# Latent heads spread 5, 5, 5, 1 over four second products, attention result in the normed input's room, tiles turned in halves into single PSUM banks

## The edit

The latent heads are spread over all four second products, 5, 5, 5 and 1 instead of 6, 5 and 5. The attention result oA moves from the heads' room (ML) to that of the normed input (A), which is free only after the last first product; the residual tiles ye take the place in ML, and now wait for the last head. A tile is turned as two halves of four 128-column products, each into one PSUM bank and from any of the eight, where it was one group of eight into two neighbouring banks. The waits of loads change: the decoder weights wait for normed tile 3 instead of 6, the local attention's weights for the norm maximum of block 1 instead of tile 13, and the x loads rank ahead of the constants. The scheduler's cost of a product with fewer than 230 columns, some ranks, the banks of the last second product and two orders (`behind`) change too.

```diff
--- before.py
+++ after.py
@@ -19,7 +19,7 @@
 TAIL = HID - 21 * 128
 MLA_SCALE = 1.0 / float(np.sqrt(96.0))
 BIG = 3.3895e38
-GROUPS = {(0, 0): (0, 6), (0, 1): (6, 11), (1, 0): (11, 16)}
+GROUPS = {(0, 0): (0, 5), (0, 1): (5, 10), (1, 0): (10, 15), (1, 1): (15, 16)}
 HALVES = [(0, 0), (0, 1), (1, 0), (1, 1)]
 NC = 2 + 2 * 68
 
@@ -291,11 +291,13 @@
 FIN = [t for i in range(7) for t in (8 + i, i)] + [7, 15]
 
 BY_PE = 16
+
+PACE = 3
 EVERY = [0, 1, 2, 3, 4, 5, 6, 7]
 
 
 def mm_cost(cols, n=1):
-    return n * max(cols, 110) / 512 * 0.2155 + 0.015
+    return n * max(cols, 230) / 512 * 0.2155 + 0.015
 
 
 def act_cost(cols):
@@ -334,15 +336,15 @@
 
     for t in range(16):
         r = (t // 4) * 11 + (t % 4) * 2.5
-        add("sp", "ldx", t, cost=0.4, rank=r - 30, mb=0.5)
+        add("sp", "ldx", t, cost=0.4, rank=r - 60, mb=0.5)
         add("dve", "st0", t, cost=1.6, rank=r - 22)
         add("act", "rs0", t, cost=0.5, rank=r - 21)
         add("dve", "nmr", t, cost=0.2, rank=r + 5)
         add("dve", "xb", t, cost=0.85, rank=r - 20)
         if t < BY_PE:
-            add("pe", "tp", t, cost=mm_cost(128, 8), rank=r - 20, gets=(("tp", t), 2, [0, 2, 4, 6]))
-            add("act", "te", t, 0, cost=0.6, rank=r - 20, frees=[("tp", t)])
-            add("dve", "te", t, 1, cost=0.7, rank=r - 20, frees=[("tp", t)])
+            for hf in range(2):
+                add("pe", "tp", t, hf, cost=0.36, rank=r - 5, gets=(("tp", t, hf), 1, EVERY))
+                add("dve" if hf else "act", "te", t, hf, cost=0.7 if hf else 0.6, rank=r - 20, frees=[("tp", t, hf)])
         else:
             add("sp", "tr0", t, cost=1.3, rank=r - 31, mb=0.5)
     for b in range(4):
@@ -358,7 +360,7 @@
             add("pe", "qcp", b, m, cost=mm_cost(512, 8), rank=r + 4 + m, gets=(("qcp", b, m), 1, EVERY))
             add("act" if m % 2 else "dve", "qce", b, m, cost=0.7, rank=r + 4 + m, frees=[("qcp", b, m)])
     for b in range(4):
-        r = 28.0 + b * 32.0
+        r = 22.0 + b * 32.0
         for key in ("k", "q"):
             for m in range(4):
                 rr = r + (0 if key == "k" else 6) + m
@@ -461,7 +463,7 @@
             wb = [6, 7] if b < 3 else EVERY
             if l == 0:
                 add("act", "yx", t, cost=1.0, rank=rr - 6)
-            add("sp", "ldy", l, t, cost=0.4, rank=rr - 10, mb=0.5)
+            add("sp", "ldy", l, t, cost=0.4, rank=rr - 10, mb=0.5, behind=[("nmx", 3, "k")] if l == 0 else ())
             for hf in range(2):
                 add("pe", "wo", l, t, hf, cost=mm_cost(512, 4), rank=rr, gets=(("wo", l, t, hf), 1, wb))
                 add("dve", "ya", l, t, hf, cost=0.75, rank=rr, frees=[("wo", l, t, hf)])
@@ -508,10 +510,10 @@
                     add("act", "ge", l, hh, m, sp, cost=0.7, rank=rr + sp * 3, frees=[("aa", l, hh, m, sp)])
                     add("dve", "md", l, hh, m, sp, cost=0.75, rank=rr + sp * 3, frees=[("aa", l, hh, m, sp)])
         w = r + 158.0
-        wide = [6, 7] if (l, hh) in GROUPS else EVERY
         for tt in range(8):
             t = hh * 8 + tt
-            rr = w + tt * 17 if (l, hh) != (1, 1) else w + (tt * 9.4 if tt < 3 else 20 * tt - 22)
+            wide = EVERY if (l, hh) == (1, 1) and tt >= 4 else [6, 7]
+            rr = w + tt * 17 if (l, hh) != (1, 1) else w + (tt * 9.4 if tt < 4 else 23.2 * (tt - 4) + 65)
             add("sp", "ldy1", l, t, cost=0.4, rank=rr - 12, mb=0.5)
             for hf in range(2):
                 for i, (m0, m1) in enumerate(W2_PARTS):
@@ -559,10 +561,10 @@
     for t in range(8):
         add("sp", "ldy2", t, cost=0.4, rank=w + 8 * t, mb=0.5)
     for t in FIN:
-        rr = w + 38 + 6.6 * FIN.index(t)
+        rr = w + 63 + 5.8 * FIN.index(t)
         add("sp", "ldxo", t, cost=0.4, rank=rr - 20, mb=0.5)
         for hf in range(2):
-            add("act", "si", t, hf, cost=0.7, rank=rr - 4)
+            add("act", "si", t, hf, cost=0.7, rank=rr - 4, behind=[("ml", 15, 3)])
         for hf in range(2):
             add("pe", "fo", t, hf, cost=mm_cost(512, 8), rank=rr + 2, gets=(("fo", t, hf), 1, EVERY))
             add("dve", "fm", t, hf, cost=0.75, rank=rr + 2, frees=[("fo", t, hf)])
@@ -697,9 +699,9 @@
             f[name] = rm.put(f"{name}{l}", n, dt, rows)
         FF.append(f)
     rm = Room(at["ML"], at["GE"])
-    oA, xo = rm.put("oA", 8 * T, BF16), rm.put("xo", 2048, F32)
+    ye, xo = rm.put("ye", 8192, F32), rm.put("xo", 2048, F32)
     xp = nc.alloc_sbuf_tensor_at("xp", [128, 2048], F32, offset=at["W1"] + 16384)
-    ye = nc.alloc_sbuf_tensor_at("ye", [128, 8192], F32, offset=at["A"])
+    oA = nc.alloc_sbuf_tensor_at("oA", [128, 8 * T], BF16, offset=at["A"])
     yz = nc.alloc_sbuf_tensor_at("yz", [128, 4096], F32, offset=at["YR"])
     wO = nc.alloc_sbuf_tensor_at("wO_sb", [128, 8192], BF16, offset=at["W1"])
     P = nc.alloc_psum_tensor("P", [128, 4096], F32)
@@ -778,14 +780,14 @@
             return P[:, o:o + n]
 
         if kind == "tp":
-            t, = key
+            t, hf = key
             L.wait_ge("xb", t)
             L.wait_ge("ceye")
-            L.take(("tp", t))
-            for c in range(8):
-                i_ = e.matmul(bank(("tp", t), 128, c * 128), xb[:, (t % 2) * 1024 + c * 128:(t % 2) * 1024 + c * 128 + 128],
-                              eye[:, :], start=True, stop=True)
-            i_.then_inc(*L.sig("tp", t))
+            L.take(("tp", t, hf))
+            for c in range(4):
+                o = (t % 2) * 1024 + hf * 512 + c * 128
+                i_ = e.matmul(bank(("tp", t, hf), 128, c * 128), xb[:, o:o + 128], eye[:, :], start=True, stop=True)
+            i_.then_inc(*L.sig("tp", t, hf))
         elif kind == "kvc":
             b, m = key
             L.wait_ge("ldw", "kv")
@@ -1066,7 +1068,8 @@
             L.wait_ge("rs0", t)
             if t >= 2:
                 if t - 2 < BY_PE:
-                    L.wait_ge("tp", t - 2)
+                    L.wait_ge("tp", t - 2, 0)
+                    L.wait_ge("tp", t - 2, 1)
                 else:
                     L.wait_ge("tr0", t - 2)
             e.tensor_scalar(out=xb[:, (t % 2) * 1024:(t % 2) * 1024 + 1024], in0=xs[:, (t % 3) * 1024:(t % 3) * 1024 + 1024],
@@ -1089,11 +1092,11 @@
                                    in1=kvr[:, :], op0=ALU.mult, op1=ALU.mult).then_inc(*L.sig("kvn", b, m))
         elif kind == "te":
             t, hf = key
-            L.wait_ge("tp", t)
+            L.wait_ge("tp", t, hf)
             if t == 0:
                 L.wait_ge("zero")
             e.tensor_copy(out=vap(HT[0], 4 * hf * HC + 16 + t * 128, [(HC, 4), (1, 128)]),
-                   in_=vap(P, L.bank(("tp", t)) * 512 + hf * 512, [(128, 4), (1, 128)])).then_inc(*L.sig("te", t, hf))
+                   in_=vap(P, L.bank(("tp", t, hf)) * 512, [(128, 4), (1, 128)])).then_inc(*L.sig("te", t, hf))
         elif kind == "qce":
             b, m = key
             L.wait_ge("qcp", b, m)
@@ -1578,7 +1581,7 @@
             k, = key
             i = ("kv", "q", "krope", "kdec", "vdec", "qrope", "qdec").index(k)
             if k not in ("kv", "q"):
-                L.wait_ge("xb", 6)
+                L.wait_ge("xb", PACE)
             for o in range(0, fw[k].shape[1], 1024):
                 e.dma_start(out=fw[k][:, o:o + 1024], in_=W[k][:, o:o + 1024]).then_inc(*L.dma(f"D_fw{i}", "ldw", k))
         elif kind == "rt":
@@ -1616,7 +1619,7 @@
                 L.wait_ge("aa", 0, 1, 21, 1)
                 L.wait_ge("md", 0, 1, 21, 1)
             else:
-                L.wait_ge("xb", 13)
+                L.wait_ge("nmx", 1, "k")
                 L.wait_ge("stb2")
             for o in range(0, 12288, 1536):
                 e.dma_start(out=AT[l]["wqkv"][:, o:o + 1536], in_=w_qkv[l, :, o:o + 1536]).then_inc(*L.dma("D_wqkv", "ldqkv", l))
@@ -1888,18 +1891,18 @@
                         ).then_inc(*L.dma(f"D_oS{n}", "sto", h, qb))
         elif kind == "ldo":
             c, = key
-            for h in range(16):
+            for h in (2 * c, 2 * c + 1):
                 for qb in range(4):
-                    if h * 4 + qb >= 62 or h // 2 == c:
-                        L.wait_ge("sto", h, qb)
-            L.wait_ge("mp", 15, 3, LAST_J[3])
-            L.wait_ge("aa", 1, 1, 2 * c + 3, 1)
+                    L.wait_ge("sto", h, qb)
+            L.wait_ge("aa", 1, 1, 21, 1)
+            L.wait_ge("gg", 1, 1, 20, 1)
             e.dma_start(out=oA[:, c * T:(c + 1) * T], in_=o_h[c * 128:c * 128 + 128, :]).then_inc(*L.dma("D_oA", "oin"))
         elif kind == "ldy2":
             t, = key
-            L.wait_ge("aa", 1, 1, 21, 1)
-            L.wait_ge("gg", 1, 1, 20, 1)
-            L.wait_ge("w2", 1, 8 + t // 2, 1)
+            L.wait_ge("mp", 15, 3, LAST_J[3])
+            L.wait_ge("sto", 15, 2)
+            L.wait_ge("sto", 15, 3)
+            L.wait_ge("w2", 1, 9 + t // 2, 1)
             L.wait_ge("sty2", 1, t)
             e.dma_start(out=z_slot(t), in_=y2_h[1][t * 128:t * 128 + 128, :]).then_inc(*L.dma(z_sem(t), "ldy2", t))
```

## What the kernel has to compute

```python
# x: (8, 2048, 1024), one entry a core
xn = _layernorm(x)
s = _L0_attn_ref(xn, ...)          # latent attention, causal
g = _silu(_L0_ffn_ref(xn, ...))    # two layers of local attention and feed-forward
return x + s * g

def _L0_attn_ref(x, ...):          # 16 heads: 64 content and 32 rotary columns
    kv_c = rmsnorm(x @ W_kv) * g_kv            # rank 256
    q_c = x @ W_q                              # rank 512
    k = concat(heads(kv_c @ W_kdec), rope(heads(x @ W_krope)))
    q = concat(heads(q_c @ W_qdec), rope(heads(q_c @ W_qrope)))
    v = heads(kv_c @ W_vdec)
    scores = q @ k.T * scale                   # masked to the causal triangle
    return (softmax(scores) @ v) @ W_o

def _layer(x, ...):                # twice
    h = shift_token(x)
    q, k, v = split(h @ wqkv)                  # 8 heads of 64, l2norm, rotary
    x = x + local_attention(q, k, v) @ wo      # windows of 512
    h = layernorm(shift_token(x)) * lg + lb
    a, g = split(h @ w1 + b1)                  # 2 x 2730
    return x + (a * gelu(g)) @ w2 + b2
```

## The kernel as it stood

| what | before |
|---|---|
| median of 3 runs | 1975.85 us |
| lowest, highest run | 1972.88, 2005.52 us |
| profiled execution, its time | 1976.62 us |
| profiled execution, span of the slowest core (core 6) | 1975.1 us |
| spans of the 8 cores | 1952.2 to 1975.1 us |
| TensorE busy | 1845.1 us (93%) |
| ScalarE busy | 977.1 us (49%) |
| VectorE busy | 811.5 us (41%) |
| GpSimd busy | 465.2 us (24%) |
| mean granted TensorE clock, core 6 | 0.983 |
| mean DMA rate | 122 GB/s |

### One profiled run, no edit

One profiled execution on the slowest core, in us unless ns is written; L12 is line 12 of the kernel. 1 busy time (PEld: TensorE's weight loads), 2 busy tenths in 40 slices (PEclk: granted clock), 3 DMA queues, 4 the chain that ended last, 5 costly groups with the idle time before them and its releaser, 6 DMA issues.

```text
span 1975.1 us, 27685 instructions; the slowest of 8 cores (1952.2 to 1975.1 us)
## 1 busy us (share of the span) xinstructions
PE 1845.1 (93%) x8543; PEld 796.5 (40%) x8714; DVE 811.5 (41%) x1437; ACT 977.1 (49%) x1415; POOL 465.2 (24%) x575
## 2 busy tenths in 40 slices
PE   3889999997999899999999999998999899999999
PEld 2334333332444344444444433333444344444443
DVE  5745467885522222222222278776422222122223
ACT  2546557776211787611378656665222887112211
POOL 1436563331322000011000153432222000110133
PEclk9989999997999999999999999997999999999999
DMA  6974431439998344445254232339998231663563
GB/s 150 209 152 128 147 89 56 110 86 175 183 202 139 73 110 121 119 77 79 41 129 116 71 104 81 108 105 182 184 184 126 65 106 42 146 120 75 152 211 128
DMA packets 166945, 241.20 MB, mean 122 GB/s; under 512 B 79962, under 2 KB 96874, under 8 KB 166676
## 3 DMA queue, kind: packets, MB, share of 16 engines
q1 hardware_dynamic: 127636, 166.01, 29.5%
q0 software_dynamic: 39168, 73.42, 24.7%
HBM read 239.35 MB, written 60.83 MB: 152 GB/s over the span
## 4 chain that ended last, share of the span: by engine, by line
PE 79%; DVE 5%; DMA 5%; ACT 4%; issue 4%; SPq 1%; POOL 1%; DVEq 0%; ACTq 0%; POOLq 0%
PE P L989 27%; PE P L1004 15%; PE P L1019 6%; PE P L1033 5%; PE P L894 5%; PE P L947 3%; PE P L1043 3%; PE P L964 3%; PE P L935 2%; PE P L976 2%; PE P L830 2%; PE P L852 1%; DMA hA<-nb 1%; DMA hB<-nb 1%; ACT mT L1542 1%
## 5 line engine op out<-in xcount | busy, mean ns | idle before, releaser
L1530 ACT ACTIVATE gl<-P,cols 128x512 bf16<-128x512 f32 (+1 forms) x176 | 120.9, 687 | 477.8 <-PE P L989 461.1
L1542 ACT ACTIVATE mT<-P,negc 128x1024 bf16<-128x1024 f32 (+1 forms) x320 | 301.6, 983 | 74.9 <-PE P L1019 72.6
L989 PE MATMUL P<-hA,w 128*128 128x512 bf16 x1348 | 299.8, 382 | 9.8 <-DVE yt L1234 5.1
L989 PE MATMUL P<-hB,w 128*128 128x512 bf16 x1347 | 297.3, 380 | 5.1 <-ACT gl L1530 1.9
L1004 PE MATMUL P<-w,mida 128*128 128x512 bf16 x1000 | 244.8, 379 | 2.4 <-DVE midb L1289 1.1
L1694 POOL DMA_DIRECT2D w<-w x176 | 94.0, 540 | 558.7 <-PE P L989 499.2
L1289 DVE SCALAR_TENSOR_TENSOR mida<-P,cols,gl 128x512 bf16<-128x512 f32 x128 | 96.0, 750 | 312.0 <-ACT gl L1530 312.0
L989 PEld LDWEIGHTS P<-hA,w 128*128 128x128 bf16 x1376 | 134.9, 98 | 173.8 <-issue 14.8
L989 PEld LDWEIGHTS P<-hB,w 128*128 128x128 bf16 x1376 | 134.3, 98 | 167.5 <-issue 6.9
L1480 ACT ACTIVATE pT<-P,lgt 128x1024 bf16<-128x1024 f32 (+1 forms) x224 | 171.6, 792 | 55.9 <-PE P L947 36.5
L1019 PE MATMUL P<-qh,kh 96*128 96x512 bf16 (+3 forms) x640 | 162.3, 347 | 11.8 <-ACT mT L1542 10.9
(11 more groups left out here) (167 smaller groups left out, 2235.1 us busy)
## 6 DMA issues: line engine op xcount, KB each, us to landing
w<-w POOLq DMA_DIRECT2D x220, 256.0 KB, 6.9
yw<-y_h SPq DMA_DIRECT2D x24, 512.0 KB, 3.8
y_h<-yw SPq DMA_DIRECT2D x24, 512.0 KB, 2.7
y_h<-yt SPq DMA_DIRECT2D x18, 512.0 KB, 3.1
xs<-x SPq DMA_DIRECT2D x16, 512.0 KB, 7.3
y_h<-ytx SPq DMA_DIRECT2D x14, 512.0 KB, 4.5
vh<-v_h SPq DMA_DIRECT2D x9, 768.0 KB, 7.4
v_h<-vs SPq DMA_DIRECT2D x16, 384.0 KB, 4.0
```

Source lines behind the costliest of these rows:

```text
L989: i_ = e.matmul(bank((kind, l, hh, m, sp)), FF[l]["w1"][:, n * 2048 + c * 256 + o:n * 2048 + c * 256 + o + 128], hcol(HT[1 - l], c, hh * 1 ...
L1530: e.activation(out=FF[l]["gl"][0:rows[1] - rows[0], n * 512:n * 512 + 512], in_=bank(tile, rows=rows), func=AF.Gelu, bias=lcol(l, "b1g", m ...
L1542: e.activation(out=FF[l]["mT"][:, n * 1024 + lo:n * 1024 + hi], in_=bank(("ms", h, qb, j), hi - lo, lo), func=AF.Exp, bias=negc[:, h:h + 1 ...
```

## A guess before measuring

The prediction took TensorE as full in most of the span and waiting as the front's limit. Sum: 1976 - 8 (front) - 3 (heads) + 1 (tail) = 1966 us, 8 times in 10 between 1950 and 1979.

## Timing with the edit

New time over old: 1.011, so slower.

The kernel after is slower: the ratio to the kernel before is 1.011, with a 95% interval of 1.0094 to 1.0126. Its runs took 1992.79 to 1997.11 us, with a median of 1996.35 us; the forecast was 1966 us. Ratios here leave out executions in the chip's slower state, of the kernel before one of 2005.52 us and one of 2239.76 us.

What follows compares the result with a forecast made beforehand.

Steps and rivals of the forecast that it cites:

- The front gains 8 us of its idle time: First 150 us: less waiting for x loads, decoder weights and PSUM saves 8 of TensorE's 47.6 idle us.
- The 6 MB leave a full stretch, and this costs nothing: Second block's weights leave 50 to 100 us, where DMA share is 0.94; claimed free, as first use is far later.
- Five heads instead of six gain 3 us: Beside a second product, balance shifts from ScalarE towards TensorE; 3 us gained of 5.1 us waits for ScalarE's exponential.
- The tail costs 1 us: One head more in the tail, and 4 MB of attention result to load beside y, x and output weights: 1 us charged.
- The strongest way to the other side: The 4 MB delay residual tiles, tail loses some 15 us; earlier decoder loads slow x, taking the front's gain: 1983 us.

## Afterwards

### Why the prediction was wrong

The main cause of the outcome is the late load of the first local attention's weights. The change releases these 6 MB at the norm maximum of block 1 (the second of four blocks of 512 tokens) instead of at normed tile 13. They then travel while the decoded queries go through six staging slots to HBM, and one DMA store of 128 KB takes a median of 18.2 us and up to 23.9. VectorE waits 20.7 us for a slot, GpSimd's squares wait for VectorE, and TensorE stands for 19.4 us at 155 us of the span. With only this part put into the kernel before, the kernel was slower by a ratio of 1.0085 (1.0053 to 1.0117), and a single wait of 18.7 us appeared. With three quarters of this load left out of the kernel after, and the order of every engine kept, the ratio to before fell from 1.011 to 1.0026. That the place is bad doesn't make the old release good: with the load released at normed tile 13 again in the kernel after, the ratio was still 1.0083 (1.0042 to 1.0125).

The second cause is the scheduler's cost of narrow products, at least 230 columns instead of 110. Set back in the kernel after, it took the ratio from 1.011 to 1.0049, though the wait at 155 us stayed. With this cost and only a quarter of the load, the rest of the change ran at 0.9948 (0.9923 to 0.9973) of the kernel before, 1963 us in the median. Since 4.5 MB of load are missing there, it isn't a time that the change could have reached as it is, and that it lies near the forecast of 1966 us proves nothing for the forecast.

Point by point:

- **The front gains 8 us of its idle time.** The direction was right and the size too small: measured at equal work, the kernel after was 16.0 us ahead at 150 us of the span (median of the 8 cores). The waits of the transposes fell from 33.4 to 27.6 us and those of the front's other products, norm sums aside, from 13.1 to 5.3. Which of the parts gave this (x loads first, decoder weights issued at 28.0 us instead of 44.5, halves in single banks) was not run alone.
- **The 6 MB leave a full stretch, and this costs nothing, since their first use is far later.** This is the step that failed. The first use was indeed late, at 223.6 us against an issue at 143.9. But the argument looked at who needs the load, and not at who shares the DMA engines with it. At its new place the load met the stores that free the staging slots, and TensorE stood for 19.4 us. It also had the old place wrong: in the kernel before these 6 MB were issued at 107.2 us, so they never lay in the stretch from 50 to 100 us. At the old place single stores were just as slow during the load, but TensorE had tiles to turn and projections to do that need no slot: it was busy for 13.95 of the 14 us from 117 to 131. In the kernel after, 16 us ahead, the load met the decoding of the queries instead, whose results go through the slots. The lead and the price of the load are not independent: with the load released early again the stall at 155 us vanished, but the lead shrank from 16.0 to 6.8 us.
- **What the step left out: the scheduler's cost of narrow products.** The forecast passed over this one line, as it changes no arithmetic. It changes the order of TensorE's work wherever 128-column products stand. In the kernel before eight products of 128 columns start at 43.42 us and the next product at 43.87, so one takes 0.056 us. The Trainium skill, "TensorE: Matmul & The Clock Gate", section "Wait — 56ns, not 53.3ns?", gives 55.6 ns from start to start for 128 columns at full clock, and the trace agrees with its 0.056 us. With the floor at 110 columns the scheduler charges such a product 128/512 x 0.2155 = 0.054 us, with the floor at 230 it charges 0.097. With the higher cost the waits of the latent value products for the masked tile rose from 0.9 to 6.8 us and those of the local value products from 7.9 to 13.3, and both fell back, to 0.4 and 8.0, with the lower cost. That the scheduler took TensorE to be busy for longer than it was, and so placed too little work ahead of such a wait, fits these numbers but is argued and not shown. Nor is all of the slow loss explained: from 175 to 550 us of the span 12.9 us went, and 5.6 still with the lower cost.
- **Five heads instead of six gain 3 us.** They didn't: this term was sized from the 5.1 us that TensorE waited for ScalarE's exponential from 650 to 820 us, beside six heads, and beside five heads the same wait is 5.2 us. With heads 6, 5 and 5 again in the kernel after the ratio was 1.0091 (1.0068 to 1.0115) in place of 1.011, and TensorE's waits, as the mean of the 8 cores, were 123.9 us in place of 123.8.
- **The tail costs 1 us, and its DMA traffic may cost 15.** The small charge held, as far as can be told, and the feared way did not come. From 1900 to 1940 us the DMA share rose from 0.60 to 0.76, and TensorE was busy for 39.84 of 40 us; past 1450 us the kernel after lost 2.2 us in all, read to some 3 us.
- **The strongest way to the other side, 1983 us, through late loads of the tail and slowed loads of x.** The time did end on that side, at 1996 us, but by neither of the two, so there was no foresight in it. Nor does its sum come out: 15 us lost in the tail and nothing gained in the front make 1976 - 3 + 15 = 1988 us.

### What to carry to other kernels

When a large load is moved, look at what else is on the DMA engines at its new place, above all at stores whose slots are used again: here a load in flight for 25 us stalled TensorE for 19.4 us, though its own data were needed only 80 us later. Two remedies suggest themselves, and no run shows either: to place such a load where TensorE has that much work that needs no slot, and anew after every change that moves this work; or to store in longer rows what now goes out in rows of 384 bytes. And in a kernel whose order comes from a cost table, check a changed cost against the trace: it can cost as much as a changed instruction (here 1.011 against 1.0049, or 0.6%).

### What the runs showed of the hardware

- Between a load and a store in flight together, the DMA engines moved one packet for one: 841 of the load to 822 of the stores, and 575 to 572 in the kernel before at its own load. The store's packets were of 0.39 KB and the load's of 2.7 KB on average, so the store got 0.32 MB of 2.62, an eighth of the bytes. The query stores behind it in its queue moved no packet in these 16 us, and took a median of 18.2 us to land in place of 3.0 with three quarters of the load left out.
- TensorE ran slowly behind the stall, but no more so than behind a short wait. The granted clock was 0.58 from 154 to 174 us, where TensorE stood, and 0.70 in the 6 us behind it; its levels are 1.2 and 2.4 GHz. The twelve products of the norm sum that ended the stall took 4.40 us, the same twelve elsewhere 2.76. With three quarters of the load left out TensorE waited only 2.57 us at this point, the granted clock was 0.61 in the 4.4 us behind it, and the twelve took 4.44 us.
